# Rotary attention: 64-column value products for a pair of heads in one PSUM bank, key sums by their own products, unrolled batches

## Chip, cores and metric

The kernel runs on one core of one Trainium2 chip. The metric is the device time of one execution in microseconds (us), lower is better. The engines are PE (TensorE), DVE (VectorE), ACT (ScalarE), POOL (GpSimd) and SP (SyncE, which issues DMAs). Each works through its own queue in order; semaphores tie the queues together.

## What is computed

The program is a chain of residual blocks over x of 4 batches x 512 tokens x 256: a mixture of experts (8 experts), rotary attention, the experts again, a float8 feed-forward, windowed attention and the feed-forward again. Only the rotary attention is changed. It has 16 query heads of 16 columns and 4 key/value heads with values of 64 columns:

```python
qkv = x @ W_attn
q, k = _apply_rope(q, sin, cos), _apply_rope(k, sin, cos)
scores = jnp.einsum("bkgqd,bkld->bkgql", qg, k) / D_K ** 0.5
probs = jax.nn.softmax(scores, axis=-1)
ctx = jnp.einsum("bkgql,bkle->bkgqe", probs, v)
return ctx @ W_out + b_out
```

## The kernel before

`rotary_attention_phase` (lines 592 to 1161) works on one batch at a time. The 16 heads form 8 pairs; the two heads of a pair, f = 0 and 1, use different key/value heads and lie on two halves of the partitions (0 to 63 and 64 to 127) in `qst`, `kst`, `qA`, `qB` and `ksT`. A pair takes one "slot" of the order that `slot(p)` (line 614) writes out by hand; PE, ACT and DVE all walk this one list, each picking out its own work. NT = 4 tiles of 128 tokens make a batch.

The items of a slot, and their lines on PE:

- `T TB p` and `T TA p` (line 1104): four transposes of a pair's queries into the bank `T_ps`, which ACT copies to `qB` or `qA` (line 865). `T_ps` is a single bank: every T and Y waits until the last use of it was taken away (`bank`, line 1070).
- `A p j` (line 1127): the first scores of query tile j, one float32r product for each head of the pair, 48 rows each. DVE reduces both to their maxima (line 974) into `M`; after j = 3 it writes the negated maxima as two more columns of the queries (lines 953 and 954). There is one pair of banks, so A j waits for the reduction of j - 1.
- `S p f k` (line 1137): scores again, keys on the partitions, in a ring of three banks. ACT takes the exponential into `PT` (line 904).
- `V p f k` (line 1146): float32 products of `V` (128 columns: 64 of values and 64 of ones) with `PT`, four per head, into bank f of `V_ps`. The ones give the sums of the softmax on the other 64 partitions. PE starts the values of a head while the rest of its exponentials run, spread between other items.
- DVE normalises each head by itself (`normalise`, line 957): a transpose of the sums, a reciprocal, a transpose back, and a product into `cf`, all on 64 partitions. ACT rounds `cf` to `cT_h` (line 883, `context_hi`), POOL makes the rest `cT_l` (line 816, `context_lo`).
- `Y half i` (line 1116): the output product of two token tiles from four pairs, 24 products; DVE adds it to X (line 986).
- `T F n` and `T K n`: the projections of the next batch (F0 and F1 transposes, F2 to F9 products, even ones with 320 columns of queries and keys, odd ones with 256 of values) and the transposes of its keys. Beside F0 and F1, DVE makes the low half (line 945, `split_lo`).

Rotation and the key and query columns of the next batch are made on POOL (lines 741 to 785), those of the first batch on DVE. ACT copies the values from `qkv` to `V` (line 876). The first and the last batch are written out, the two between run in a loop (`sequences`, line 713, `Fori`). The statistics and the normalised rows of the next batch are worked on DVE in slots 0 and 1. Before the slots there is a prologue for the first batch; the expert rows of the block ahead are gathered by POOL into `cT_l` and added on DVE (line 558) in the first slots.

Of the kernel before, what the change touches and what calls it, by code (L numbers as in the profile page):

```python
# [17 lines left out]
P = 128  # L18
D = 256
KD = D // P  # L20
# [571 lines left out]
def rotary_attention_phase(nc, sems, tag, glob, n_batch, W_attn, W_out, b_out, cos_sin, y_dram):  # L592
# [20 lines left out]

    def slot(p):

        def pair(kind, q, *rest):  # L620
            return (kind, q % PAIRS, *rest, q // PAIRS)
# [12 lines left out]
    def is_first(b):  # L634
        return isinstance(b, int) and b == 0

    def is_last(b):
        return isinstance(b, int) and b == n_batch - 1

    fillers = [*range(KD), *range(KD, NF, 2), *range(KD + 1, NF, 2)]  # L640
    prologue = [("T", f"F{n}", 0) for n in fillers] + [("T", n, 0) for n in ("K0", "TA0", "TA1")]
    prologue += [("A", 0, j, 0) for j in range(NT)]
    every = [x for p in range(PAIRS) for x in slot(p)]
    epilogue = [("V", PAIRS - 1, 1, k, -1) for k in range(NT)] + [("Y", 1, i, -1) for i in range(2)]

    def order(b):

        return [x for x in every if not (x[-1] == 1 and is_last(b)) and not (x[-1] == -1 and is_first(b))]

    ahead_names = [x[1] for x in every if x[0] == "T" and x[-1] == 1]  # L650

    def uses(items):
        return [x[1] for x in items if x[0] == "T"]

    def use(b, name):

        if name in ahead_names:
            if is_first(b):
                return uses(prologue).index(name)
            b = b - 1  # L660
        return len(uses(prologue)) + len(uses(every)) * b + uses(order(b)).index(name)

    def y_use(b, half, i):
        return NT * b + 2 * half + i

    with ExitStack() as stack:
# [4 lines left out]
        wo_raw = mem.sb("wo_raw", [P, PAIRS, D], F32)  # L671
# [11 lines left out]
        qkv = mem.sb("qkv", [P, NT, NQK + NV], F32)  # L683
        turn = mem.sb("turn", [P, NH + NKV, 2, HALF], F32)
        straight = mem.sb("straight", [P, NH + NKV, DK], F32)
        rope = mem.sb("rope", [P, NT, NH + NKV, DK], F32)
        V = mem.sb("V", [P, NT, NKV, 2 * DV], F32)
        qst = mem.sb("qst", [P, NT, 2, G, 2, SW], F32R)
# [5 lines left out]
        PT = mem.sb("PT", [P, 2, NT, L], F32)  # L694
        sumT = mem.sb("sumT", [P, L], F32)
# [12 lines left out]
            "wa_in wo_in b_in cs_in wa_hi wo_hi w_lo mvs rsd xn xlo xb vst stq stk tt tev "  # L708
            "ones rot a mx mcol sT ex pv cfd chi clo y res met met_pool dve pool").split()}

        block = stack.enter_context(nc.Block())

        def sequences(eng, body):

            body(0)
            with eng.Fori(1, n_batch - 1) as b:
                body(b)
            body(n_batch - 1)
# [12 lines left out]
        def filler_bank(of, n):  # L731

            turn = fillers.index(n) % 3 if is_first(of) else 0
            return V_ps[:, turn - 1, :] if turn else T_ps[:, :]

        def first_scores(of, p, j):

            return S_ps if is_first(of) and p == 0 and j % 2 else A_ps


        def rotate(eng, ops, own, b, j):

            eng.wait_ge(s["tev"], use(b, f"F{KD + 2 * j}") + 1)
            src = qkv[:, j, 0:NQK].rearrange("p (h f c) -> p h f c", f=2, c=HALF)
            flat = qkv[:, j, 0:NQK].rearrange("p (h c) -> p h c", c=DK)
# [7 lines left out]
            for A in range(2):  # L753
                h = slice(2 * G * A, 2 * G * (A + 1))
                own.mark(ops.tensor_tensor(rope[:, j, h, :].rearrange("p (i f) c -> p f i c", f=2),
                                                 straight[:, h, :].rearrange("p (f i) c -> p f i c", f=2),
                                                 turned[:, h, :].rearrange("p (f i) c -> p f i c", f=2), ALU.add))
            ops.tensor_tensor(rope[:, j, NH:, :], straight[:, NH:, :], turned[:, NH:, :], ALU.add).then_inc(s["rot"], 1)

        def key_columns(eng, ops, own, b, j):  # L760

# [3 lines left out]
            if not is_first(b):  # L765
                eng.wait_ge(s["tt"], use(b - 1, "K1") + 1)
# [1234 lines left out]
```

## Time and profile before

| what | value |
|---|---|
| three runs, median (lowest to highest) | 1595.82 us (1593.87 to 1597.61) |
| profiled execution, from its first to its last instruction | 1593.5 us |
| part of it in the rotary attention | about 205 to 732 us |
| instructions | 23906 |

The profiled execution is one of its own; its time is the span, 2.3 us below the median of the runs. In the timeline, each line gives the start (us from the start of the span), the time until the end of the last instruction merged into the line, the engine, line, operation, output and inputs by their names in the program, shapes and count; in brackets the idle time before it and what ended it. For matmuls the rows give the rows and columns of the array in use (48*128, 128*128). Matmuls are pipelined and their ends are modelled, so the time between starts says more than a length.

### The profile page before, as it was taken

How to read it: one execution, taken by the hardware profiler on the slowest of the kernel's cores; microseconds unless marked ns; L12 is line 12 of the kernel's file. 1: busy time of each engine (PE TensorE's matmuls, PEld its weight loads, DVE VectorE, ACT ScalarE, POOL GpSimd, SP SyncE). 2: the span in 40 equal slices, each digit the busy share in tenths (PEclk: the TensorE clock that was granted, in tenths of full speed). 3: DMA queues.
4: the chain of work that ended last, by engine and by line, in shares of the span. 5: the costliest groups of instructions: out<-in, count | busy, mean ns of one | idle time of the engine just before them, and what ended most of it. 6: DMA issues, size and time to landing. Idle time of an engine off the chain costs nothing. (4 is left out here: it accounts for less than half of the span.)

```text
span 1593.5 us, 23906 instructions
## 1 busy us (share of the span) xinstructions
PE 1407.6 (88%) x7992; PEld 1093.4 (69%) x8028; DVE 995.1 (62%) x1961; ACT 690.8 (43%) x1611; POOL 528.1 (33%) x503
## 2 busy tenths in 40 slices
PE   5799748999999999998569938979999999999898
PEld 5799634455455455447569936858899989899777
DVE  6445478667767776766595666746555555556465
ACT  2344324444443444441325413436555555555453
POOL 5455351331331241103635616454211111112153
PEclk9999858999999999996789977989999999999999
DMA  7444120000000000003435312012000000000101
GB/s 271 151 142 146 51 66 1 0 1 1 1 1 0 0 0 1 1 1 126 151 107 171 97 34 99 1 53 67 14 1 1 1 2 1 1 1 1 64 15 40
DMA packets 51269, 75.02 MB, mean 47 GB/s; under 512 B 4033, under 2 KB 42081, under 8 KB 51169
## 3 DMA queue, kind: packets, MB, share of 16 engines
q1 hardware_dynamic: 48096, 65.30, 12.4%
q0 software_dynamic: 3072, 8.39, 1.6%
q8 instruction: 62, 1.02, 0.3%
q14 instruction: 39, 0.31, 0.1%
HBM read 57.17 MB, written 16.52 MB: 46 GB/s over the span
## 5 line engine op out<-in xcount | busy, mean ns | idle before, releaser
L1146 PE MATMUL gqa_V_ps<-gqa_PT,gqa_V 128*128 128x512 f32 x512 | 261.9, 624 | 0.0
L974 DVE TENSOR_REDUCE gqa_M<-gqa_A_ps 128x2 f32<-128x1024 f32 x126 | 153.6, 1219 | 65.7 <-PE gqa_A_ps L1127 64.7
L904 ACT ACTIVATE gqa_PT<-gqa_S_ps 128x512 f32<-128x512 f32 x256 | 135.5, 598 | 73.9 <-PE gqa_S_ps L1137 72.0
L1349 POOL TENSOR_TENSOR win_E<-win_E,win_inverse 128x512 f32<-128x512 f32 x64 | 66.6, 1041 | 303.3 <-DVE win_inverse L1472 303.3
L1387 ACT ACTIVATE win_E<-win_S_ps,win_negmax 128x128 f32<-128x128 f32 x256 | 90.5, 365 | 129.5 <-DVE win_negmax L1468 129.5
L1146 PEld LDWEIGHTS gqa_V_ps<-gqa_PT,gqa_V 128*128 128x128 f32 x512 | 84.9, 191 | 89.0 <-issue 73.6
L322 ACT ACTIVATE moe_hg<-moe_bank 128x320 f32<-128x320 f32 x128 | 56.0, 438 | 164.5 <-PE moe_bank L516 98.1
L277 POOL TENSOR_TENSOR moe_wi_l<-moe_wi_raw,moe_wi_h 128x2048 fp32r<-128x2048 f32 x16 | 73.8, 4610 | 134.4 <-ACT moe_wi_h L308 134.4
L527 PE MATMUL moe_bank<-moe_wo_h,moe_h_h 128*128 128x256 f32 x384 | 110.2, 287 | 0.0
L527 PE MATMUL moe_bank<-moe_wo_h,moe_h_l 128*128 128x256 f32 x384 | 108.7, 283 | 0.0
L527 PE MATMUL moe_bank<-moe_wo_l,moe_h_h 128*128 128x256 f32 x384 | 108.6, 283 | 0.0
L1766 POOL TENSOR_TENSOR ffn_f_l<-ffn_f,ffn_f_h 128x512 fp32r<-128x512 f32 x48 | 62.3, 1300 | 85.8 <-ACT ffn_f_h L1789 85.8
L816 POOL TENSOR_TENSOR gqa_cT_l<-gqa_cf,gqa_cT_h 128x512 fp32r<-128x512 f32 x32 | 40.8, 1276 | 147.7 <-ACT gqa_cT_h L883 147.7
L516 PE MATMUL moe_bank<-moe_xs_h,moe_wi_h 128*128 128x320 f32 x256 | 63.7, 332 | 26.3 <-ACT moe_hg L322 22.4
L1542 PE MATMUL win_S_ps<-win_kT_h,win_qT_h 128*128 128x128 f32 x256 | 79.4, 310 | 1.5 <-DVE win_qT_l L1463 1.5
L280 POOL TENSOR_TENSOR moe_wo_l<-moe_wo_raw,moe_wo_h 128x2048 fp32r<-128x2048 f32 x16 | 76.1, 4758 | 0.0
L1472 DVE RECIPROCAL win_inverse<-win_sums 128x4 f32<-128x4 f32 x64 | 11.4, 178 | 100.7 <-ACT win_E L1387 100.7
L527 PEld LDWEIGHTS moe_bank<-moe_wo_h,moe_h_h 128*128 128x128 f32 x384 | 73.5, 192 | 0.9
L1127 PEld LDWEIGHTS gqa_A_ps<-gqa_ksT,gqa_qA 48*128 48x128 f32 x252 | 24.3, 188 | 72.1 <-issue 54.1
L527 PEld LDWEIGHTS moe_bank<-moe_wo_l,moe_h_h 128*128 128x128 f32 x384 | 73.7, 192 | 0.0
L1127 PE MATMUL gqa_A_ps<-gqa_ksT,gqa_qA 48*128 48x512 f32 x252 | 64.8, 509 | 10.0 <-DVE gqa_M L974 5.4
L527 PEld LDWEIGHTS moe_bank<-moe_wo_h,moe_h_l 128*128 128x128 f32 x384 | 73.6, 192 | 0.0
(285 smaller groups left out, 3988.4 us busy)
## 6 DMA issues: line engine op xcount, KB each, us to landing
moe_wi_raw<-in_L_ffn_wi SPq DMA_DIRECT2D x16, 1024.0 KB, 5.4
moe_wo_raw<-in_L_ffn_wo SPq DMA_DIRECT2D x16, 1024.0 KB, 8.6
moe_xg<-slots SPq DMA_DIRECT2D x16, 256.0 KB, 7.7
expert_rows<-moe_ys SPq DMA_DIRECT2D x16, 256.0 KB, 2.2
slots<-moe_h_l SPq DMA_DIRECT2D x5, 512.0 KB, 8.6
all_X<-in_L_attn_x SPq DMA_DIRECT2D x4, 512.0 KB, 5.6
win_raw<-in_L_attn_Wo SPq DMA_DIRECT2D x8, 256.0 KB, 2.9
win_raw<-in_L_attn_Wq SPq DMA_DIRECT2D x6, 256.0 KB, 3.1
```

What stands on the lines that cost most here:

```text
L277: nc.gpsimd.tensor_tensor(wi_l[:, j], wi_raw[:, j], f32(wi_h[:, j]), ALU.subtract).then_inc(s["wi_lo"], 1)
L280: nc.gpsimd.tensor_tensor(wo_l[:, j], wo_raw[:, j], f32(wo_h[:, j]), ALU.subtract).then_inc(s["wo_lo"], 1)
L516: last = nc.tensor.matmul(hp[c % HRING][:, 0:CAP], a[:, j, k, c * P:(c + 1) * P], b[:, k, :], start=(i == 0), stop=(i == len(steps) - 1))
L527: last = nc.tensor.matmul(yp[i][:, 0:D], a[:, c, t0:t0 + P], b[:, j, c, :], start=(c == 0 and n == 0), stop=(c == KF - 1 and n == 2))
L904: nc.scalar.activation(PT[:, f, k, :], S_ps[:, n % SRING, :], ACT.Exp, scale=SCALE).then_inc(s["ex"], 1)
L974: nc.vector.tensor_reduce(M[:, j, p, :], first_scores(b + o, p, j)[:, 0:2, 0:L], AX.X, ALU.max).then_inc(s["mx"], 1)
L1127: ins = nc.tensor.matmul(first_scores(of, p, j)[:, f, 0:L], qA[r, p % 2, j * P:(j + 1) * P], ksT[r, p // G, :], start=True, stop=True)
L1146: ins = nc.tensor.matmul(V_ps[:, f, 0:L], V[:, k, 2 * (p // G) + f, :], PT[:, f, k, :], start=(k == 0), stop=(k == NT - 1))
L1349: nc.gpsimd.tensor_tensor(E[:, t % 2, :, :], E[:, t % 2, :, :], inverse[:, t % 2, :].unsqueeze(2).to_broadcast([P, BLK * PAIRS, KEYS]), AL ...
L1387: ins = nc.scalar.activation(E[:, t % 2, i, :], S_ps[:, t % 2, i, :], ACT.Exp, bias=negmax[:, t % 2, i:i + 1], scale=SCALE, accum_out=sums ...
L1542: ins = nc.tensor.matmul(out, lhs(a, k), rhs(c, k), start=(n == 0 and not accumulate), stop=accumulate or n == len(work) - 1, skip_group_c ...
L1766: nc.gpsimd.tensor_tensor(f_l[:, c % 2, i, :], f[:, i % 2, :], f32(f_h[:, c % 2, i, :]), ALU.subtract).then_inc(s["flo"], 1)
```

## The change

`slot(g)` now counts pairs through all batches (g = 0 to 31), and every engine walks one unrolled list; there is no loop over batches. Values keep 64 columns: the two heads' products go to partitions 0 to 63 and 64 to 127 of one bank, g % 2, in two groups of four (key tiles 0, 1 and 2, 3), heads alternating. The sums are made apart: POOL adds neighbouring exponentials (`add_keys`, two additions for each half), and a product with a tile of ones (`U`, four products) sums them into the other bank. DVE normalises the pair in one go, on 128 partitions, in two pieces: `R` (transpose, reciprocal, transpose) and `C` (the product into `cf`). S runs through the key tiles with the heads alternating. `V`, `qst` have two copies (by batch), the projected values go from PSUM to `V` without a stop in `qkv`, `query_columns` works by token tile instead of by pair and moves to slots 3 to 6 on POOL, `wo_raw` lies in the tile of the added exponentials, and the output products Y of the second half move from slots 0 and 1 of the next batch to slots 4 and 5. `H` is the copy to `cT_h`, `I` and `N` the statistics and rows of the next batch.

```diff
-    def slot(p):
-        ahead = [pair("A", p + 1, j) for j in range(NT)]
-        prev = [pair("V", p - 1, 1, k) for k in range(NT)]
-        refill = ("T", f"TA{(p + 2) % PAIRS}", (p + 2) // PAIRS)
-        extra = {0: ([], [("T", "K1", 0)], [("Y", 1, 0, -1)]), 1: ([("Y", 1, 1, -1)], [("T", "F0", 1)], []),
-                 2: ([("T", "F1", 1)], [("T", "F2", 1)], []), 6: ([("T", f"F{NF - 1}", 1)], [("Y", 0, 0, 0)], []), 7: ([("T", "K0", 1)], [("Y", 0, 1, 0)], [])}
-        x = extra[p] if p in extra else ([("T", f"F{2 * p - 3}", 1)], [("T", f"F{2 * p - 2}", 1)], [])
-        steps = prev[0:1] + [("T", f"TB{p}", 0)] + prev[1:2] + [ahead[0]] + [("S", p, 0, k, 0) for k in range(3)] + prev[2:4] + [ahead[1]]
-        steps += x[0] + [("S", p, 0, 3, 0), ("S", p, 1, 0, 0), ("S", p, 1, 1, 0), ("V", p, 0, 0, 0), ("V", p, 0, 1, 0), refill]
-        steps += [ahead[2], ("S", p, 1, 2, 0), ("S", p, 1, 3, 0), ("V", p, 0, 2, 0)] + x[1] + [ahead[3], ("V", p, 0, 3, 0)]
-        return steps + x[2]
+    def slot(g):
+        b, p = g // PAIRS, g % PAIRS
...
+        x0, x1 = {0: (turned(b, "K1"), []),
+                  1: (turned(b + 1, "F0"), turned(b + 1, "F1")),
+                  2: (turned(b + 1, "F2"), turned(b + 1, "F4")),
+                  3: (turned(b + 1, "F6"), turned(b + 1, "F8")),
+                  4: (rows(b - 1, 1, 0), turned(b + 1, "F3")),
+                  5: (rows(b - 1, 1, 1), turned(b + 1, "F5")),
+                  6: (turned(b + 1, "F7", "F9"), rows(b, 0, 0)),
+                  7: ([], rows(b, 0, 1))}[p]
+        late = [("V", g - 1, 1)] if g else []
+        steps = ([("H", g - 2)] if g > 1 else []) + late
+        steps += (turned(b + 1, "K0") if p == PAIRS - 1 else []) + [("T", b, f"TB{p}")] + ahead(0)
+        if p == 0:
+            steps += [("I", b + 1, 0)]
+        steps += [("S", g, 0, 0), ("S", g, 0, 1), ("S", g, 1, 0)]
+        steps += ([("U", g - 1)] if g else []) + ahead(1) + ([("R", g - 1)] if g else [])
+        if p == 0:
+            steps += [("I", b + 1, 1)]
+        steps += [("S", g, 1, 1)] + x0 + [("S", g, 2, 0)]
+        c, q = (g + 2) // PAIRS, (g + 2) % PAIRS
+        steps += turned(c, f"TA{q}") + ahead(2) + [("S", g, 2, 1), ("V", g, 0)] + ahead(3)
+        if p == 0:
+            steps += [("N", b + 1)]
+        steps += ([("C", g - 1)] if g else []) + [("S", g, 3, 0), ("S", g, 3, 1)] + x1
+        return steps
...
+            def add_keys(g, i):
+                pool.wait_ge(s["ex"], 8 * g + 4 * i + 4)
+                if g:
+                    pool.wait_ge(s["us"], g)
+                for f in range(2):
+                    nc.gpsimd.tensor_tensor(PS[:, i, f, :], PT[:, f, 2 * i, :], PT[:, f, 2 * i + 1, :], ALU.add
+                                            ).then_inc(s["add"], 1)
...
+            for g in range(NP):
+                b, p = g // PAIRS, g % PAIRS
+                if g > 1:
+                    context_lo(g - 2)
+                if b + 1 < n_batch:
+                    if p == 2:
+                        add_bias(b + 1)
+                    if 3 <= p < 3 + NT:
+                        rotate(*here, b + 1, p - 3)
+                        key_columns(*here, b + 1, p - 3)
+                        query_columns(*here, b + 1, p - 3)
+                add_keys(g, 0)
+                if p == 0:
+                    deviations(b + 1)
+                add_keys(g, 1)
...
-            def normalise(b, p, f):
-                dve.wait_ge(s["pv"], NH * b + 2 * p + f + 1)
-                at, ones = slice(f * DV, (f + 1) * DV), slice((1 - f) * DV, (2 - f) * DV)
-                own.link(nc.vector.transpose(sumT[at, :], V_ps[ones, f, :]))
...
+            def reciprocals(g):
+                dve.wait_ge(s["us"], g + 1)
+                nc.vector.transpose(sumT[:, :], V_ps[:, (g + 1) % 2, :]).then_inc(s["sumt"], 1)
+                dve.wait_ge(s["sumt"], g + 1)
+                own.link(nc.vector.reciprocal(inverse[:, :, 0:1], sumT[:, :].rearrange("p (n c) -> p n c", c=32)[:, :, 0:1]))
+                own.mark(nc.vector.transpose(rec[:, :].rearrange("p (n c) -> p n c", c=32),
+                                             inverse[:, :, 0:1].to_broadcast([P, L // 32, 32])))
+            def context(g):
+                own.wait()
+                dve.wait_ge(s["pv"], 2 * g + 2)
+                if g > 1:
+                    dve.wait_ge(s["clo"], g - 1)
+                nc.vector.tensor_tensor(cf[:, g % 2, :], V_ps[:, g % 2, :], rec[:, :], ALU.mult).then_inc(s["cfd"], 1)
...
-                        ins = nc.tensor.matmul(V_ps[:, f, 0:L], V[:, k, 2 * (p // G) + f, :], PT[:, f, k, :],
-                                               start=(k == 0), stop=(k == NT - 1))
+            def values(g, half):
+                b, p = g // PAIRS, g % PAIRS
+                pe.wait_ge(s["ex"], 8 * g + 4 * half + 4)
+                if half == 0:
+                    pe.wait_ge(s["tev"], turn_of(b, f"F{NF - 1}") + 1)
+                    wait(pe, s["sumt"], g)
+                for k in (2 * half, 2 * half + 1):
+                    for f in range(2):
+                        ins = nc.tensor.matmul(V_ps[f * DV:(f + 1) * DV, g % 2, 0:L], V[:, b % 2, k, 2 * (p // G) + f, :],
+                                               PT[:, f, k, :], start=(k == 0), stop=(k == NT - 1))
+                ins.then_inc(s["pv"], 1)
+            def key_sums(g):
+                wait(pe, s["cfd"], g)
+                for i in range(2):
+                    pe.wait_ge(s["add"], 4 * g + 2 * i + 2)
+                    for f in range(2):
+                        ins = nc.tensor.matmul(V_ps[f * DV:(f + 1) * DV, (g + 1) % 2, 0:L], ones[:, :], PS[:, i, f, :],
+                                               start=(i == 0), stop=(i == 1))
+                ins.then_inc(s["us"], 1)
```

The last batch's slots are followed by an epilogue: H, the second half of the last values, U, R, C, H and the two remaining Y.

## Rows read from the trace of the kernel before

**Rows 1.** The page: span, and PE's busy time, share and instructions.

```profile
span 1593.5 us, 23906 instructions
PE 1407.6 (88%) x7992; PEld 1093.4 (69%) x8028; DVE 995.1 (62%) x1961; ACT 690.8 (43%) x1611; POOL 528.1 (33%) x503
```

**Rows 2.** Timeline of ACT: the copies of qB, one per slot, at several places.

```profile
238.78 0.60 ACT L865 ACTIVATE gqa_qB<-gqa_T_ps 128x512 fp32r<-128x512 f32 x1 [6.08 <-PE gqa_T_ps L1056]
...
360.66 0.60 ACT L865 ACTIVATE gqa_qB<-gqa_T_ps 128x512 fp32r<-128x512 f32 x1 [5.57 <-PE gqa_T_ps L1056]
...
423.44 0.60 ACT L865 ACTIVATE gqa_qB<-gqa_T_ps 128x512 fp32r<-128x512 f32 x1 [2.73 <-PE gqa_T_ps L1056]
437.72 0.60 ACT L865 ACTIVATE gqa_qB<-gqa_T_ps 128x512 fp32r<-128x512 f32 x1 [2.73 <-PE gqa_T_ps L1056]
...
484.08 0.60 ACT L865 ACTIVATE gqa_qB<-gqa_T_ps 128x512 fp32r<-128x512 f32 x1 [5.68 <-PE gqa_T_ps L1056]
...
677.30 0.60 ACT L865 ACTIVATE gqa_qB<-gqa_T_ps 128x512 fp32r<-128x512 f32 x1 [2.57 <-PE gqa_T_ps L1056]
690.03 0.60 ACT L865 ACTIVATE gqa_qB<-gqa_T_ps 128x512 fp32r<-128x512 f32 x1 [2.58 <-PE gqa_T_ps L1056]
705.75 0.60 ACT L865 ACTIVATE gqa_qB<-gqa_T_ps 128x512 fp32r<-128x512 f32 x1 [5.57 <-PE gqa_T_ps L1056]
```

**Rows 3.** Timeline of PE in a slot without extra turns.

```profile
677.10 1.02 PE L1146 MATMUL gqa_V_ps<-gqa_PT,gqa_V 128*128 128x512 f32 x2
...
679.19 1.99 PE L1146 MATMUL gqa_V_ps<-gqa_PT,gqa_V 128*128 128x512 f32 x4
681.10 0.50 PE L1127 MATMUL gqa_A_ps<-gqa_ksT,gqa_qA 48*128 48x512 f32 x2
681.44 0.63 PE L1137 MATMUL gqa_S_ps<-gqa_qB,gqa_ksT 50*128 50x512 f32 x3
682.00 1.98 PE L1146 MATMUL gqa_V_ps<-gqa_PT,gqa_V 128*128 128x512 f32 x4
...
685.08 0.50 PE L1127 MATMUL gqa_A_ps<-gqa_ksT,gqa_qA 48*128 48x512 f32 x2 [0.66 <-ACT gqa_qA L865]
685.42 0.62 PE L1137 MATMUL gqa_S_ps<-gqa_qB,gqa_ksT 50*128 50x512 f32 x2
```

**Rows 4.** Timeline of DVE in the same slot.

```profile
681.21 0.71 DVE L962 STREAM_TRANSPOSE gqa_sumT<-gqa_V_ps 64x512 f32<-64x512 f32 x1 [1.11 <-PE gqa_V_ps L1146]
681.96 0.25 DVE L963 RECIPROCAL gqa_inverse<-gqa_sumT 64x16 f32<-64x16 f32 x1
682.24 0.71 DVE L964 STREAM_TRANSPOSE gqa_rec<-gqa_inverse 64x512 f32<-64x512 f32 x1
682.98 0.69 DVE L966 TENSOR_TENSOR gqa_cf<-gqa_V_ps,gqa_rec 64x512 f32<-64x512 f32 x1
683.71 1.23 DVE L974 TENSOR_REDUCE gqa_M<-gqa_A_ps 128x2 f32<-128x1024 f32 x1
685.62 1.23 DVE L974 TENSOR_REDUCE gqa_M<-gqa_A_ps 128x2 f32<-128x1024 f32 x1 [0.69 <-PE gqa_A_ps L1127]
```

**Rows 5.** Two lines of the program: count, length in ns (least/median/most), first and last start.

```profile
L1146 PE MATMUL gqa_V_ps<-gqa_PT,gqa_V x512: 592/592/1220, 242.7 to 720.2; 128*128 128x512 f32 x171
...
L953 DVE TENSOR_SCALAR gqa_qst<-gqa_M x32: 174/183/3941, 233.4 to 704.6; 128x8 fp32r<-128x8 f32 x32
```

**Rows 6.** Groups by line, 205 to 725 us: busy us, mean ns, idle us before.

```profile
L986 DVE TENSOR_TENSOR all_X<-all_X,gqa_T_ps 128x512 f32 (+1 forms) x14 | 9.6, 684 | 27.0 <-PE gqa_T_ps L1116 26.9
...
L816 POOL TENSOR_TENSOR gqa_cT_l<-gqa_cf,gqa_cT_h 128x512 fp32r<-128x512 f32 x32 | 40.8, 1276 | 147.7 <-ACT gqa_cT_h L883 147.7
```

**Rows 7.** Timeline of PE, 705 to 707 us: the transposes of TB and the first S.

```profile
705.09 0.63 PE L1056 MATMUL gqa_T_ps<-all_ident,gqa_qst 128*128 128x128 f32 x4
...
706.50 0.97 PE L1137 MATMUL gqa_S_ps<-gqa_qB,gqa_ksT 50*128 50x512 f32 x3
```

**Rows 8.** Timeline of ACT in the slot of rows 3: the two exponentials behind the S of 685.42.

```profile
685.86 1.09 ACT L904 ACTIVATE gqa_PT<-gqa_S_ps 128x512 f32<-128x512 f32 x2 [0.80 <-PE gqa_S_ps L1137]
```

More of the change, by code:

```diff
@@ L646, in order @@
[L646 to L661, printed above, removed]
@@ L663, in y_use, with ahead, turned, rows @@
-    def y_use(b, half, i):
+    NP = PAIRS * n_batch
+    def slot(g):
+        b, p = g // PAIRS, g % PAIRS
+        def ahead(j):
+            return [("A", g + 1, j)] if g + 1 < NP else []
+        def turned(c, *names):
+            return [("T", c, n) for n in names] if c < n_batch else []
+        def rows(c, half, i):
+            return [("Y", c, half, i)] if c >= 0 else []
+        x0, x1 = {0: (turned(b, "K1"), []),
[22 more added lines that the diff above has]
+        return steps
@@ new lines, in rotary_attention_phase @@
+    fillers = [*range(KD), *range(KD, NF, 2), *range(KD + 1, NF, 2)]
+    prologue = [("T", 0, f"F{n}") for n in fillers] + [("T", 0, n) for n in ("K0", "TA0", "TA1")]
+    prologue += [("A", 0, j) for j in range(NT)]
+    epilogue = [("H", NP - 2), ("V", NP - 1, 1), ("U", NP - 1), ("R", NP - 1), ("C", NP - 1), ("H", NP - 1)]
+    epilogue += [("Y", n_batch - 1, 1, i) for i in range(2)]
+    every = prologue + [x for g in range(NP) for x in slot(g)] + epilogue
+    turns = [x[1:] for x in every if x[0] == "T"]
@@ L664, in y_use, with turn_of, y_turn @@
+    def turn_of(b, name):
+        return turns.index((b, name))
+    def y_turn(b, half, i):
         return NT * b + 2 * half + i
@@ L754, in rotate @@
                 h = slice(2 * G * A, 2 * G * (A + 1))
[L755 to L758, printed above, removed]
@@ L794, in _ @@
             nc.gpsimd.memset(f32(kst[:, :, :, KA:KB]), 1.0).then_inc(s["ones"], 1)
-            start = own.n
-            STEPS = NT * (5 + 1) + PAIRS
             here = (pool, nc.gpsimd, own)
@@ L997, in _ @@
                 own.mark(nc.vector.bn_stats(stats[:, j, :], X[:, j, :]))
-            statistics(0, begun=True)
-            normalise_rows(0)
-            run(0, prologue[:NF])
+            rows_statistics(nc, dve, own, s, X, 0, stats, mv, veps, begun=True)
+            rows_normalise(nc, dve, s, X, 0, mv, rstd, xn, 1)
             here = (dve, nc.vector, own)
-            dve.wait_ge(s["cs_in"], 16)
-            dve.wait_ge(s["ones"], 4)
-            for j in range(NT):
-                rotate(*here, 0, j)
-                key_columns(*here, 0, j)
@@ new lines, in project @@
+            def project(b, half, i):
+                pe.wait_ge(s["w_lo"], 2)
+                for j in (2 * i, 2 * i + 1):
+                    out = T_ps[:, (j % 2) * D:(j % 2 + 1) * D]
+                    for q in range(G):
+                        p = G * half + q
+                        if j % 2 == 0:
+                            pe.wait_ge(s["clo"], PAIRS * b + p + 1)
+                        for n, (a, c) in enumerate(PARTS):
+                            ins = nc.tensor.matmul(out, cT[a][:, p, j * P:(j + 1) * P], wo[c][:, p, :],
+                                                   start=(q == n == 0), stop=(q == G - 1 and n == 2))
+                ins.then_inc(s["y"], 1)
@@ new lines, in _ @@
+            for item in every:
+                what, *at = item
+                if what == "T" and at[1][0] == "F" and at[0] == 0:
+                    wait(pe, s["tev"], turn_of(*at) - 2)
+                elif what in "TY":
+                    bank(*last)
+                if what in "TY":
+                    last = item
+                if what == "T":
+                    if tuple(at) == (0, "TB0"):
+                        pe.wait_ge(s["ones"], 4)
+                    turned(*at)
+                elif what == "Y":
+                    project(*at)
+                elif what == "A":
+                    scores_to_compare(*at)
+                elif what == "S":
+                    scores(*at)
+                elif what == "V":
+                    values(*at)
+                elif what == "U":
+                    key_sums(*at)
```

458 lines of the change are left out of this document (178 added, 280 removed).

## Prediction

> **What bounds the kernel now.** I read the page first: the span is 1593.5 us and PE is busy for 88% of it [rows 1]. The three runs shown have a median of 1595.82 us; the sum below is made against the profiled execution, and its difference is then added to that median. Next I read the copies of qB on ScalarE, one per pair of heads, as a clock for the attention's 32 slots [rows 2]. A slot that carries nothing but attention lasts 12.73 us (677.30 to 690.03). One with two projection turns takes 14.28, one with an output turn Y 15.72, so a Y turn costs 2.99. The two batches of the loop last 123.42 each (360.66 to 484.08), and the batch ahead of the loop 121.88 (238.78 to 360.66). The extra turns simply add up, which is how a bound engine looks. The timeline of PE in the plain slot confirms it [rows 3]: the products follow one another, and the only wait is 0.66 us ahead of one first-score product. That wait is put down to ScalarE, but the reduction before it ended at 684.94 [rows 4], 0.14 us earlier, so VectorE ended it. PE bounds this stage, with VectorE close behind.
>
> **What the slot spends on values.** A float32 product appears as two records, 16 records per slot (512 in all), each at least 592 ns long [rows 5]. Two in a row last 1.02, so a record takes PE 0.43; four between score products take 1.91 (679.19 to 681.10), so entering and leaving cost 0.19 [rows 3]. Eight products cost 6.9 of the 12.73 us.
>
> **Part 1, 64-column products and sums of their own.** Per slot there are now 12 products, in three groups of four (values, values, sums), each alternating the two heads. No matmul of this stage in the trace uses half of the columns, so a group is bounded from both sides. Without overlap it costs 8 x 0.43 + 0.19 = 3.63. With both heads wholly side by side it costs 4 x 0.43 + 0.19 = 1.91. The nearest rows are the first scores, whose two products lie on separate halves of the rows: both are over in 0.50, and the next product starts after 0.34 [rows 3]. Halves do run together there. But a value product is two records on the same half, and PE takes records in order: head 0's second waits for its first, and head 1's first, which comes behind it, starts with it. That leaves five record times: 5 x 0.43 + 0.19 = 2.34, which I take. Three groups are 7.0, where eight full products cost 6.9: no work is saved here.
>
> The Trainium skill (TensorE: Matmul & The Clock Gate, Measured speedup vs the span model) lets products on different tiles of the array take the time of one, plus about 4 ns per tile. The first scores agree with it; by it a group would be 1.91 and the sum below would come out near 1579, the first rival.
>
> **Part 2, one normalisation per pair.** Two chains of 0.71 + 0.25 + 0.71 + 0.69 = 2.36 us become one [rows 4]. The residual on 128 partitions x 512 takes 0.684, against 0.69 for the product on 64 [rows 4, 6], so 128 partitions cost no more. VectorE saves 2.36 per slot. It lies beside PE, except that VectorE's order now fixes new waits.
>
> **Part 3, the new order, walked from the start of V(g-1,1).** The group ends at 2.34. TB follows. From TB's first transpose to the first S is 1.41 (705.09 to 706.50) [rows 7], since nothing but one A stands between: S at 3.75. Three S on both heads take 0.56 (681.44 to 682.00) [rows 3], so sums start at 4.31 and A(1) at 6.65. Its reduction starts 0.54 later and takes 1.23 [rows 3, 4]: 8.42. Then VectorE transposes the sums (0.71), which V(g,0) waits for, because the sums sit in its bank: with 0.14 for the semaphore V(g,0) starts at 9.27. A(2) waits for the reduction too (8.56), and with its S ends at the same moment. V(g,0) ends at 11.61, A(3) takes 0.34, and two S start at 11.95. Their exponentials begin 0.44 later and take 1.09 [rows 3, 8]; V(g,1) now waits for all eight, so the next slot starts at 13.62. The second reduction ends at 11.4, in time for A(3). A plain slot thus goes from 12.73 to 13.62. PE waits 0.5 for qB, about 0.6 for the reduction and 1.3 for the last exponential.
>
> **Part 4, the extra turns.** In the place before the last exponentials a projection turn is free (it fits in 1.3) and a Y costs 1.45. In the place after A(1) a turn is paid in full, and its copy out of the single bank T_ps is no longer covered, since one S follows instead of five products. Slots of a middle batch, from p = 0: 15.35 (K1, and the statistics that now follow the sums on VectorE make the next reduction 1.8 late); 17.3 (the late context product holds ScalarE's context copy, which is queued ahead of qB's: 0.7; F0 waits for the split behind the sums: 3.0); 14.4; 14.4; 16.65 and 16.65 (Y, then the residual behind the sums); 17.05 (two turns and a Y); 16.45 (K0 ahead of TB 1.4, Y 1.45). The sum is 128.25, against 123.42: +4.8 for each of the two. The first batch has no Y at p = 4 and 5 and comes to about 122, level with 121.88. The last I put at +4.5.
>
> **Part 5, the rest.** GpSimd gets four additions per slot. Not shown in this form; the nearest row is the subtraction of two 128 x 512 tiles, 1.28 us [rows 6]. The second pair of additions ends 2.6 us into the slot, and the sums start at 4.31: hidden, with 1.7 to spare. Behind them are the low part of the context (1.28) and rotation with wider key and query columns, some 5.5 in four slots. GpSimd is done at 9.5, the first additions at 12.1, under 13.6. It then runs twice as long per slot; VectorE's small columns operation takes 183 ns at the median and 3941 at worst, when a long GpSimd operation runs [rows 5]; the columns have about 2 us to spare. The copies of V on ScalarE go: off the path, nothing. The loop: a slot inside it is 14.28, the plain 12.73 plus its two turns, so it cost nothing. At the end the sums, their additions and one normalisation stand in a row: 2.6 + 1.9 + 2.4 instead of 0.9 + 0.6 + 2.4, +3. The start: query columns per tile come ahead of the keys' transposes, partly under the split of the output weights: +1.
>
> **Sum.** 2 x 4.8 + 0 + 4.5 + 3 + 1 = +18, or 1595.8 + 18 = 1614 us. With its errors of order and waits (0.3 us in 32 slots is 10 us) I give this case 1600 to 1640.
>
> **Rivals.** First, whole overlap (faster): head 1's first record starts with head 0's first. Place: the three groups. Price: 0.43 off two groups in plain slots (VectorE's reduction covers the third) and off three where a turn stands ahead, about 1.1 x 31 = -35: 1579. For it: the first scores. Against: two records of one product on one half. It decides once a group is below 2.1 us. Chance 0.22.
>
> Second, no overlap: +1.29 per group, and no wait of the walk absorbs it: 3.8 x 31 = +118, 1732 us. For it: no half-column matmul here. Against: the halves of rows. Chance 0.17.
>
> Third, the additions on GpSimd are stretched by VectorE and the sums wait: from 2.1 us each; at 2.5 it is 0.8 x 32 = +26, 1640. Chance 0.06, inside the range.
>
> **How the numbers follow.** The forecast has 0.55. A measurement can tell about 0.2%, 3.2 us. Faster: the first rival (nearly all of its 0.22) and an overestimated walk (0.05): 0.27. Same: 0.07. Slower: the rest of the forecast, rivals two and three: 0.66. The range goes from below the first rival, 1568, to 1670, for a group whose weight loads are partly bare; it leaves out no overlap.
>
> **What would show it.** Right: pairs of value records of different heads that start together one record late; groups of about 2.3; plain slots of 13.6 with an idle PE ahead of V(g,1), released by ScalarE; VectorE some 75 us less busy; 17 us at p = 1. Wrong: plain slots under 12.7, or groups of 1.9 or 3.6; sums that wait for GpSimd.

## The result and the profile after

The changed kernel takes 1586.41 us (median of 4 runs, 1585.31 to 1589.71) against 1596.43 of the kernel before beside it: a ratio of 0.9946, with a 95% interval of 0.9931 to 0.9962. It is faster by 0.54%, where 1614 us was forecast. The first rival of the prediction came true.

The page, to be held against [rows 1]:

```profile
span 1588.0 us, 23534 instructions
PE 1364.4 (86%) x8284; PEld 1048.6 (66%) x8284; DVE 938.3 (59%) x1817; ACT 688.2 (43%) x1547; POOL 679.4 (43%) x583
```

PE is 43 us less busy, DVE 57 less and POOL 151 more, while the span is only 5.5 shorter. So time has gone from busy rows into idle ones. The copies of qB on ACT are again the clock of the slots [rows 2]:

```profile
242.34 0.60 ACT L869 ACTIVATE gqa_qB<-gqa_T_ps 128x512 fp32r<-128x512 f32 x1 [6.09 <-PE gqa_T_ps L1010]
...
361.24 0.60 ACT L869 ACTIVATE gqa_qB<-gqa_T_ps 128x512 fp32r<-128x512 f32 x1 [1.81 <-PE gqa_T_ps L1010]
377.16 0.58 ACT L869 ACTIVATE gqa_qB<-gqa_T_ps 128x512 fp32r<-128x512 f32 x1
394.32 0.60 ACT L869 ACTIVATE gqa_qB<-gqa_T_ps 128x512 fp32r<-128x512 f32 x1 [0.70 <-PE gqa_T_ps L1010]
...
482.64 0.60 ACT L869 ACTIVATE gqa_qB<-gqa_T_ps 128x512 fp32r<-128x512 f32 x1 [1.74 <-PE gqa_T_ps L1010]
...
606.65 0.60 ACT L869 ACTIVATE gqa_qB<-gqa_T_ps 128x512 fp32r<-128x512 f32 x1 [1.76 <-PE gqa_T_ps L1010]
...
634.25 0.60 ACT L869 ACTIVATE gqa_qB<-gqa_T_ps 128x512 fp32r<-128x512 f32 x1
646.53 0.60 ACT L869 ACTIVATE gqa_qB<-gqa_T_ps 128x512 fp32r<-128x512 f32 x1
```

A plain slot (634.25 to 646.53) lasts 12.28 us; before it was 12.73, forecast 13.62. The first batch lasts 118.90, the middle ones 121.40 and 124.01. The first two slots of a middle batch stand out, with 15.93 and 17.16 (361.24 to 394.32). The timeline of PE in a plain slot, which answers to [rows 3], shows why it is short:

```profile
633.55 0.66 PE L1010 MATMUL gqa_T_ps<-all_ident,gqa_qst 128*128 128x128 f32 x4
...
634.90 0.72 PE L1079 MATMUL gqa_S_ps<-gqa_qB,gqa_ksT 50*128 50x512 f32 x3 [0.26 <-ACT gqa_qB L869]
635.55 1.94 PE L1099 MATMUL gqa_V_ps<-gqa_PS,gqa_ones 128*64 128x512 f32 x8
637.42 0.50 PE L1069 MATMUL gqa_A_ps<-gqa_ksT,gqa_qA 48*128 48x512 f32 x2
...
639.33 0.50 PE L1069 MATMUL gqa_A_ps<-gqa_ksT,gqa_qA 48*128 48x512 f32 x2 [0.59 <-DVE gqa_M L919]
...
640.00 1.94 PE L1090 MATMUL gqa_V_ps<-gqa_PT,gqa_V 128*64 128x512 f32 x8
642.09 0.49 PE L1069 MATMUL gqa_A_ps<-gqa_ksT,gqa_qA 48*128 48x512 f32 x2 [0.15 <-DVE gqa_M L919]
...
643.97 1.94 PE L1090 MATMUL gqa_V_ps<-gqa_PT,gqa_V 128*64 128x512 f32 x8 [1.07 <-ACT gqa_PT L877]
645.84 0.55 PE L1010 MATMUL gqa_T_ps<-all_ident,gqa_qst 128*128 128x128 f32 x3
```

A group of four products is eight records, and PE's next work starts 1.87 us after the group's start (643.97 to 645.84). In the trace the records start in pairs, 6 ns apart (643.971 and 643.977), and pair follows pair after 0.43 to 0.48. That is the whole overlap: 4 x 0.43 + 0.15. The waits of the walk are all there: 0.26 for qB, 0.59 for the reduction, 1.07 for the last exponentials. A fourth, that the walk did not have, stands ahead of A(3): 0.15 for the second reduction.

The same walk with groups of 1.87 gives 13.62 - 3 x 0.47 = 12.21, and 12.28 was measured. The nearness is in part luck. With the shorter groups V(g,0) ends at 10.20, but the walk's second reduction only at 11.4 - 0.94 = 10.46, so A(3) starts at 10.60 and the walk really comes to 12.6. In the trace A(3) starts at 10.41 (642.09, counted from the group at 631.68), and the last exponentials come 0.1 sooner than the walk has them.

Taken through the sum without that wait, 31 slots x 1.41 are 44 us at most, and 1614 becomes 1570. The measured median lies 16 above that, and the profiled execution, whose own time is 1589.71, some 20. By stretch of the two profiled executions (from first copies of qB, the last residual of the attention and the end of the span):

| us | before | after | forecast, with groups of 1.87 |
|---|---|---|---|
| start to first qB | 238.78 | 242.34 | 239.8 |
| batch 0 | 121.88 | 118.90 | 110.7 |
| batch 1 | 123.42 | 121.40 | 117.0 |
| batch 2 | 123.39 | 124.01 | 117.0 |
| batch 3 to the last residual | 126.47 | 124.53 | 122.7 |
| the unchanged rest | 859.56 | 856.82 | 859.6 |

Up to the last residual the changed kernel exceeds it by 24 us (less 2.7 in the rest, which nothing in the change explains). Of the 3.6 at the start, 1.0 lies ahead of the attention, whose first rows are normalised at 205.07 before and at 206.11 now. The excess does not stand in the plain slots, but at the start and, for the most part, in the first two slots of each batch. This is the timeline of PE in those two slots of batch 1:

```profile
372.36 3.60 PE L1090 MATMUL gqa_V_ps<-gqa_PT,gqa_V 128*64 128x512 f32 x8 [1.15 <-ACT gqa_PT L877]
...
377.80 0.73 PE L1079 MATMUL gqa_S_ps<-gqa_qB,gqa_ksT 50*128 50x512 f32 x3 [0.82 <-ACT gqa_qB L869]
378.45 1.94 PE L1099 MATMUL gqa_V_ps<-gqa_PS,gqa_ones 128*64 128x512 f32 x8
...
384.43 0.63 PE L1010 MATMUL gqa_T_ps<-all_ident,gqa_qst 128*128 128x128 f32 x4 [2.35 <-issue]
...
385.64 3.22 PE L1090 MATMUL gqa_V_ps<-gqa_PT,gqa_V 128*64 128x512 f32 x8
```

Two groups take 3.60 and 3.22 in place of 1.94. The busy times by window (length, then PE, PEld, DVE, ACT, POOL, then the granted clock) tell why: 0.51 and 0.57 stand where the group is long, that is nearly all of it at the 1.2 GHz level, and 1.00, the 2.4 GHz level, between them.

```profile
372.40:375.80 3.40, 3.40 (x8) 0.66 (x8) 3.37 (x6) 0.00 (x0) 2.48 (x2) 0.51 0.02 5
378.50:380.30 1.80, 1.80 (x9) 0.44 (x8) 0.00 (x0) 1.41 (x3) 0.11 (x1) 1.00 0.00 0
385.70:388.70 3.00, 3.00 (x9) 0.59 (x8) 1.06 (x1) 0.60 (x1) 0.00 (x0) 0.57 0.00 0
```

Ahead of the second PE had idled 2.35 us, waiting for a split on VectorE; ahead of the first 1.15. So in these two places a wait is paid twice: as idle time, and as 1.3 to 1.7 us in the group behind it. It is not so everywhere: in the plain slot above a wait of 1.07 stands ahead of a group of 1.94. In the whole trace seven of the 96 groups are long, 3.11 to 3.68, together some 11 us over 1.94.

The granted clock of the whole attention says the same. From the first copy of qB to the last residual it is 0.98 before and 0.95 in the changed kernel; 0.03 of 489 us are some 15 us of full clock, an estimate of the most that this can cost. For a stretch of 123 us, most of the third batch, in the kernel before and in the changed one (windows as above):

```profile
477.00:600.00 123.00, 118.62 (x479) 63.02 (x480) 87.88 (x132) 55.04 (x116) 35.71 (x69) 1.00 0.00 0
...
477.00:600.00 123.00, 109.71 (x542) 52.26 (x540) 75.19 (x99) 54.91 (x100) 73.48 (x85) 0.96 0.00 1
```

VectorE in the same stretch (timeline of DVE):

```profile
373.60 2.39 DVE L585 TENSOR_SCALAR gqa_xn<-all_X,all_mv,all_rstd 128x256 f32<-128x256 f32 x4
375.92 0.68 DVE L940 TENSOR_TENSOR gqa_cf<-gqa_V_ps,gqa_rec 128x512 f32<-128x512 f32 x1
...
382.01 0.71 DVE L929 STREAM_TRANSPOSE gqa_sumT<-gqa_V_ps 128x512 f32<-128x512 f32 x1
...
383.68 0.65 DVE L913 TENSOR_TENSOR gqa_xt_l<-gqa_T_ps,gqa_xt_h 128x512 fp32r<-128x512 f32 x1
```

The context product (375.92) waits behind the normalised rows, and the split (383.68) behind the transposed sums. On 128 partitions the transposition and the context product cost what 64 cost before [rows 4], as Part 2 had it. Two lines of the program, as [rows 5] (length in ns, least, median, most), and ahead of the second the same operation in the kernel before:

```profile
L818 POOL TENSOR_TENSOR gqa_PS<-gqa_PT x128: 1257/1274/1318, 246.4 to 712.7; 128x512 f32<-128x512 f32 x128
```

```profile
L954 DVE SCALAR_TENSOR_TENSOR gqa_qst<-gqa_M,gqa_qst x32: 173/175/445, 237.3 to 704.8; 128x8 fp32r<-128x8 f32 x32
...
L924 DVE SCALAR_TENSOR_TENSOR gqa_qst<-gqa_M,gqa_qst x32: 173/1220/1258, 240.9 to 699.3; 128x8 fp32r<-128x8 f32 x32
```

GpSimd's additions cost 1.27 us, as forecast. The second of VectorE's two small columns operations now takes nearly the length of one of them.

### The profile page after: what moved, and what is told of

It reads as the page before. It is cut to its first block and busy times, and to the rows that moved or that the text cites. A ratio compares the mean times of both kernels' runs of the same rounds, so it can differ in the third digit from the quotient of the medians.

```text
span 1588.0 us, 23534 instructions
## 1 busy us (share of the span) xinstructions
PE 1364.4 (86%) x8284; PEld 1048.6 (66%) x8284; DVE 938.3 (59%) x1817; ACT 688.2 (43%) x1547; POOL 679.4 (43%) x583
## 5 line engine op out<-in xcount | busy, mean ns | idle before, releaser
L818 POOL TENSOR_TENSOR gqa_PS<-gqa_PT 128x512 f32<-128x512 f32 x128 | 160.7, 1277 | 187.5 <-ACT gqa_PT L877 184.5
L877 ACT ACTIVATE gqa_PT<-gqa_S_ps 128x512 f32<-128x512 f32 x256 | 141.3, 597 | 157.4 <-PE gqa_S_ps L1079 155.9
L1090 PE MATMUL gqa_V_ps<-gqa_PT,gqa_V 128*64 128x512 f32 x512 | 132.9, 642 | 14.5 <-ACT gqa_PT L877 14.0
L1079 PE MATMUL gqa_S_ps<-gqa_qB,gqa_ksT 50*128 50x512 f32 x256 | 75.5, 441 | 11.2 <-ACT gqa_qB L869 11.2
L1090 PEld LDWEIGHTS gqa_V_ps<-gqa_PT,gqa_V 128*64 128x64 f32 x512 | 32.4, 142 | 75.1 <-issue 52.1
```

The costliest lines, as they stand in the source:

```text
L818: nc.gpsimd.tensor_tensor(PS[:, i, f, :], PT[:, f, 2 * i, :], PT[:, f, 2 * i + 1, :], ALU.add).then_inc(s["add"], 1)
L877: nc.scalar.activation(PT[:, f, k, :], S_ps[:, n % SRING, :], ACT.Exp, scale=SCALE).then_inc(s["ex"], 1)
L1079: nc.tensor.matmul(S_ps[:, n % SRING, 0:L], ksT[r, p // G, k * P:(k + 1) * P], qB[r, p % 2, :], start=True, stop=True).then_inc(s["sT"], 1)
L1090: ins = nc.tensor.matmul(V_ps[f * DV:(f + 1) * DV, g % 2, 0:L], V[:, b % 2, k, 2 * (p // G) + f, :], PT[:, f, k, :], start=(k == 0), stop= ...
```

## The experiments

The ratios are against the kernel before on the same chip, with 95% intervals. The changed kernel stands at 0.9946.

**Head after head.** In a group, the products of head 0 first:

```diff
-                for k in (2 * half, 2 * half + 1):
-                    for f in range(2):
+                for f in range(2):
+                    for k in (2 * half, 2 * half + 1):
```

(and the same two loops exchanged in the sums, behind one wait for all four additions.)

> Same products and same output, but inside each group of four the two of head 0 come first and then the two of head 1. Theory (a product runs beside the next one in order where the two lie on different column halves): only the border of the two heads overlaps, so three product times remain: a group of about 2.7 us in place of 1.87, three groups in each of 32 slots less what the waits of the slot absorb: +45 to +80 us, 1630 to 1668. Rival (each column half works off its own queue, whatever the order): groups stay at 1.9 and the time at 1586. Rival (nothing runs side by side, a 64-column product is simply half as dear): 1586 too, to be told from the second by the next run.

Measured: 1587.12 us, 0.9944 (0.9925 to 0.9963). The timeline of PE:

```profile
640.29 1.94 PE L1090 MATMUL gqa_V_ps<-gqa_PT,gqa_V 128*64 128x512 f32 x8
```

The order does not matter, so the theory of neighbours falls. The records still start in pairs, now 14 ns apart (640.295 and 640.309) in place of 6. That fits head 1's first product being taken two products further down the program and started at once.

**One half.** All four products of a group on one column half:

```diff
-  matmul(V_ps[f * DV:(f + 1) * DV, g % 2, 0:L], ..., start=(k == 0), stop=(k == NT - 1))
+  matmul(V_ps[half * DV:(half + 1) * DV, g % 2, 0:L], ..., start=(k % 2 == f == 0), stop=(k % 2 == f == 1))
-  matmul(V_ps[f * DV:(f + 1) * DV, (g + 1) % 2, 0:L], ..., start=(i == 0), stop=(i == 1))
+  matmul(V_ps[i * DV:(i + 1) * DV, (g + 1) % 2, 0:L], ..., start=(f == 0), stop=(f == 1))
```

> All four products of a group now write one column half (values of the first two key tiles and first sums the lower, the others the upper), so that no two neighbours of a group lie on different halves; the sums over heads and keys that make the output the attention are left out, the number and size of the products stays. Theory (overlap of the halves makes the gain): a group takes 8 x 0.43 + 0.19 = 3.6 us, +1.7 in three groups of 32 slots, less what waits absorb: +120 to +165 us, 1706 to 1751. Rival (a 64-column product costs half by its size alone): 1586, groups of 1.9.

Measured: 1681.30 us, 1.0545 (1.0526 to 1.0564), 95 us above the changed kernel. The timeline of PE in a plain slot:

```profile
711.65 1.95 PE L1099 MATMUL gqa_V_ps<-gqa_PS,gqa_ones 128*64 128x512 f32 x8
...
716.11 3.65 PE L1090 MATMUL gqa_V_ps<-gqa_PT,gqa_V 128*64 128x512 f32 x8
...
721.60 3.65 PE L1090 MATMUL gqa_V_ps<-gqa_PT,gqa_V 128*64 128x512 f32 x8 [1.17 <-ACT gqa_PT L877]
```

The two groups of values take 3.65, their records one by one, and 3.58 from their start to PE's next work: 64 columns alone save nothing, the overlap does. My text had the sums wrong: they put two products on the lower half and the next two on the upper, so a group has both halves, and at 1.95 it runs as a pair again, across four products in the order lower, lower, upper, upper. With the run before this is settled: each half works off its own products and does not wait for the other's. Two groups in place of three explain why 95 came instead of 120: 31 slots x 2 x 1.71 are 106, less what waits absorb.

**No additions.** GpSimd's four additions and the waits for them left out:

```diff
-                add_keys(g, 0)
                 if p == 0:
                     deviations(b + 1)
-                add_keys(g, 1)
```

(and the waits of PE and ScalarE for them.)

> GpSimd's four additions per slot are left out; the sums read a buffer that is filled once. Theory (the additions are hidden; what they stretch on VectorE, the small columns operation from 0.28 to 1.15 us, has slack ahead of the next turn TB): within 5 us of 1586. Rival (the stretched columns operation holds up TB, 0.9 us in each slot): 25 us faster, 1561. Rival of the prediction (the sums wait for the additions): 10 us or more faster, with a wait of the sums on GpSimd in the trace of the changed kernel, which I did not see.

Measured: 1577.89 us, 0.9892 (0.9874 to 0.9910): 8.5 below the changed kernel, between the two figures. Plain slots stay at 12.28 to 12.30, so there the additions are hidden, and so is the stretched columns operation. That is back to

```profile
L921 DVE SCALAR_TENSOR_TENSOR gqa_qst<-gqa_M,gqa_qst x32: 173/175/177, 238.9 to 683.4; 128x8 fp32r<-128x8 f32 x32
```

(lengths of one line, as above). The profiled execution is the shortest of the six (1566.50, 11 below their median), so its stretches cannot be added up to 8.5; in it the gain lies at the start (2.0) and in the first two slots of the batches. In the first of batch 1, 13.88 in place of 15.93, the four normalised rows take 1.38 in place of 2.39, and the group of values behind them is back at 1.94. So the additions do hold up VectorE, and in this trace it costs time only where VectorE has a long row of work.

**The loop.** The kernel before with the batch loop of this phase written out:

```diff
-            body(0)
-            with eng.Fori(1, n_batch - 1) as b:
-                body(b)
-            body(n_batch - 1)
+            for b in range(n_batch):
+                body(b)
```

> The kernel before with its batch loop in this phase written out, nothing else. Theory (the loop cost nothing): 1593 to 1599, no difference that can be measured. Rival (the loop's starts and ends on four engines cost 1 to 3 us each of two turns, and that is part of the gain of the change): 3 to 6 us faster, near 1590.

Measured: 1593.57 us, 0.9990 (0.9976 to 1.0003). The interval holds no difference, as Part 5 said. It also holds 3 us, so a small part of the gain is not excluded.

**Scores early.**

```diff
-  ... ahead(2) + [("S", g, 2, 1), ("V", g, 0)] + ahead(3)
+  ... ahead(2) + [("S", g, 2, 1), ("S", g, 3, 0), ("S", g, 3, 1), ("V", g, 0)] + ahead(3)
...
-  steps += ([("C", g - 1)] if g else []) + [("S", g, 3, 0), ("S", g, 3, 1)] + x1
+  steps += ([("C", g - 1)] if g else []) + x1
```

> The last two score products of a slot stand ahead of the first group of values instead of behind the fourth first-score product, so that the last exponentials run beside that group. Theory (PE's order sets the time, and the wait of about 1.1 us ahead of the second group of values lies on the path): that wait falls to under 0.3 us; 14.0 us of it stand between 205 and 725 us, of which a part comes back as a wait for VectorE's reductions: 8 to 20 us faster than the changed kernel, 1566 to 1578. Rival (the slot is by now held by VectorE's four reductions and the normalisation, and the wait only changes its place): within 3 us of 1586.

Measured: 1575.57 us, 0.9879 (0.9864 to 0.9893), 11 below the changed kernel. The timeline of PE:

```profile
629.95 0.65 PE L1079 MATMUL gqa_S_ps<-gqa_qB,gqa_ksT 50*128 50x512 f32 x3
630.53 1.94 PE L1090 MATMUL gqa_V_ps<-gqa_PT,gqa_V 128*64 128x512 f32 x8
632.40 0.50 PE L1069 MATMUL gqa_A_ps<-gqa_ksT,gqa_qA 48*128 48x512 f32 x2
632.84 1.94 PE L1090 MATMUL gqa_V_ps<-gqa_PT,gqa_V 128*64 128x512 f32 x8
```

The wait ahead of V(g,1) is gone, and the plain slot is 11.43. The wait that the walk foresaw was real and on the path.

**F0 early.** In the second slot, the turn F0 ahead of the sums:

```diff
-  steps += [("S", g, 0, 0), ("S", g, 0, 1), ("S", g, 1, 0)]
+  steps += [("S", g, 0, 0), ("S", g, 0, 1), ("S", g, 1, 0)] + (x0 if p == 1 else [])
...
-  steps += [("S", g, 1, 1)] + x0 + [("S", g, 2, 0)]
+  steps += [("S", g, 1, 1)] + (x0 if p != 1 else []) + [("S", g, 2, 0)]
```

> In the second slot of the first three batches the first turn of the next batch's rows (F0) moves ahead of the sums, so that VectorE splits it before it transposes the sums. Theory (the 2.35 us that PE waits there for the split, and the 1.3 to 1.7 us of the group behind it at the lower clock, are both on the path): 7 to 12 us faster, 1574 to 1579. Rival (only the wait itself goes, since the next wait sets the clock back all the same, or the split delays the reduction): 0 to 5 us faster.

Measured: 1570.47 us, 0.9843 (0.9825 to 0.9862), 16 below the changed kernel and more than expected. In the profiled execution (1577.6, the longest of the five) the second slots of batches 0 and 2 take 13.64 and 13.60 in place of 18.82 and 19.68. In batch 1 it is still 16.53, by the wait that the next run removes:

```profile
366.13 1.94 PE L1090 MATMUL gqa_V_ps<-gqa_PT,gqa_V 128*64 128x512 f32 x8 [1.15 <-ACT gqa_PT L877]
...
371.57 1.22 PE L1079 MATMUL gqa_S_ps<-gqa_qB,gqa_ksT 50*128 50x512 f32 x3 [2.49 <-ACT gqa_qB L869]
...
373.77 3.68 PE L1099 MATMUL gqa_V_ps<-gqa_PS,gqa_ones 128*64 128x512 f32 x8
```

A wait of 2.49, and a group of 3.68 behind it. The first row is the same group behind the same 1.15 that took 3.60 in the changed kernel, and here takes 1.94. So a wait of that length does not decide the clock by itself; what does was not settled.

**Context first.**

```diff
+        steps += ([("C", g - 1)] if g else [])
         if p == 0:
             steps += [("N", b + 1)]
-        steps += ([("C", g - 1)] if g else []) + [("S", g, 3, 0), ("S", g, 3, 1)] + x1
+        steps += [("S", g, 3, 0), ("S", g, 3, 1)] + x1
```

> In the first slot of each batch VectorE multiplies the previous context by its reciprocals before it normalises the next batch's rows, not after. Theory (the late context holds ScalarE's context copy, and that holds the copy of qB of the second slot, which is queued behind it; PE waits 0.82 us there in one batch and 2.49 in the next, with groups at the lower clock behind): 2 to 7 us faster, 1579 to 1584. Rival (the reduction of the next slot, which still stands behind the normalisation, sets the same time): within 2 us.

Measured: 1580.34 us, 0.9905 (0.9890 to 0.9920), 6 below the changed kernel. Timeline of PE, the second slot of batch 1:

```profile
372.86 0.73 PE L1080 MATMUL gqa_S_ps<-gqa_qB,gqa_ksT 50*128 50x512 f32 x3 [0.25 <-ACT gqa_qB L870]
...
379.76 1.09 PE L1011 MATMUL gqa_T_ps<-all_ident,gqa_qst 128*128 128x128 f32 x4 [2.36 <-issue]
...
381.93 3.68 PE L1091 MATMUL gqa_V_ps<-gqa_PT,gqa_V 128*64 128x512 f32 x8
```

The wait for qB is back at 0.25 and the first slot at 13.67; the wait for F0's split stays, with the long group behind it.

**Halves normalised.** Each of the four operations of the normalisation on 64 partitions twice:

```diff
-  nc.vector.transpose(sumT[:, :], V_ps[:, (g + 1) % 2, :])
+  for f in range(2):
+      r = slice(f * DV, (f + 1) * DV)
+      nc.vector.transpose(sumT[r, :], V_ps[r, (g + 1) % 2, :])
```

(semaphores left out here; and so for the reciprocals, their transposition and the context product.)

> The normalisation of a pair of heads is done on 64 partitions twice, as the kernel before did it, everything else as changed. Theory (one chain in place of two lies beside PE for the most part, but its transposition of the sums stands between two reductions and ahead of the first group of values, so its second half is paid): VectorE 2.36 us busier per slot, V(g,0) and the reduction behind it later by 0.7 to 1.6 us: +15 to +45 us, 1601 to 1631. Rival (all of it lies beside PE): within 5 us of 1586.

Measured: 1663.61 us, 1.0438 (1.0418 to 1.0459), 77 above the changed kernel and far over the expectation. Timelines of DVE and of PE, a slot with no extra turn:

```profile
678.39 1.45 DVE L931 STREAM_TRANSPOSE gqa_sumT<-gqa_V_ps 64x512 f32<-64x512 f32 x2
...
681.98 1.22 DVE L919 TENSOR_REDUCE gqa_M<-gqa_A_ps 128x2 f32<-128x1024 f32 x1
```

```profile
679.99 1.94 PE L1100 MATMUL gqa_V_ps<-gqa_PT,gqa_V 128*64 128x512 f32 x8 [0.64 <-ACT gqa_PT L877]
683.35 0.50 PE L1079 MATMUL gqa_A_ps<-gqa_ksT,gqa_qA 48*128 48x512 f32 x2 [1.43 <-DVE gqa_M L919]
...
685.22 3.26 PE L1100 MATMUL gqa_V_ps<-gqa_PT,gqa_V 128*64 128x512 f32 x8 [1.14 <-ACT gqa_PT L877]
```

The chain stands between two reductions. The first group of values waits 0.64 for the transposition of the sums, which ends at 679.84 (the view names ScalarE, but the exponential that ends there is the fifth, and the group needs four), and PE waits 1.43 for the second reduction, in place of 0.15. The two add 1.92 to a plain slot, 60 us over 31 slots, where 0.7 to 1.6 a slot was priced. Then come the exponentials (1.14), and the group behind takes 3.26, a length that groups had at the lower clock above. In this trace 16 of the 96 groups are long, 24 us over 1.94 against 11, and the granted clock of the attention is 0.91. That was not priced at all.

**Keys first.** At the start, the key columns of all tiles ahead of the query columns:

```diff
                     for j in range(NT):
                         rotate(*here, 0, j)
                         key_columns(*here, 0, j)
+                    for j in range(NT):
                         query_columns(*here, 0, j)
```

> Ahead of the first slot VectorE builds the key columns of all four tiles first and the query columns of all four after them, as before the change; the rotated rows get a buffer per tile. Theory (the start lost 3.6 us because the keys' transposes waited for the query columns of four tiles): the first copy of qB 1.5 to 3.5 us earlier and the time 1.5 to 3.5 us shorter, 1583 to 1585. Rival (the start is held by VectorE's whole row of operations, which only changes its order, since the first turn of queries needs the last of them): first copy within 0.7 us of 242.3 and the time within 1 us of 1586.4.

Measured: 1585.76 us, 0.9934 (0.9921 to 0.9947); the first copy of qB at 241.73, 0.6 earlier. By the expectation's bounds the rival holds: the order of the columns is not what costs 3.6 us at the start. The traces say more. From the first normalised rows of the attention to the first copy of qB it is 33.7 us in the kernel before and 36.2 in the changed one, 35.2 in each of the eight other runs that share its start, 35.0 here, and 34.1 in the run with four moves below, which has the keys first too. In the changed kernel's trace one VectorE operation is held up by 3.1 us while GpSimd adds the bias:

```profile
220.81 3.67 DVE L747 TENSOR_TENSOR gqa_turn<-gqa_qk,gqa_cs 128x160 f32<-128x160 f32 x2
221.30 2.75 POOL L802 TENSOR_TENSOR all_X<-all_X,gqa_bias 128x256 f32<-128x256 f32 x4
```

Here too one is held so; in the other nine none is, and several are held by less. So the order seems to cost 1.1 us (35.2 against 34.1), and such a long hold about 1 more where it falls. No run varies the hold alone, so its share is not shown. The split of the output weights holds another operation by 1.5, but in the kernel before it held one by 3.8 [rows 5].

**Three moves, and four.** Scores early, F0 early and context first together; then with keys first too.

> The scores early, F0 early and the context ahead of the normalisation, together. Theory (three waits in different places of the slot, each on the path; they gave 10.8, 15.9 and 6.1 us alone): 26 to 33 us faster than the changed kernel, 1553 to 1560. Rival (F0 early and context first take away the same loss of clock in the second slot, so that part counts once): 18 to 25 us faster, 1561 to 1568.

> The three moves and the keys first. Theory: 1.5 to 3.5 us below the run with three moves. Rival: within 1 us of it.

Measured: 1555.06 us, 0.9754 (0.9735 to 0.9773), and 1553.25 us, 0.9731 (0.9719 to 0.9744). The three moves give 31 us together (11, 16 and 6 alone), so the theory holds: three waits at different places. With them the granted clock of the attention is back at 0.98, and two of the 96 groups are long. The fourth adds nothing that can be told. Either kernel beats both the one before, by 2.5 and 2.7%, and the changed one.

## Why the prediction was wrong

**Part 1** failed. Its step was "head 0's second waits for its first, and head 1's first, which comes behind it, starts with it", giving five record times, 2.34. The group measured 1.87. The premise that PE takes records in order does not hold across the column halves: head after head and one half show that each half only waits for its own. The lower bound, 1.91, was right. So was the page of the Trainium skill that I set aside (TensorE: Matmul & The Clock Gate, Measured speedup vs the span model): products on different tiles take the time of one, some 4 ns apart by it, 6 here. The first scores, my nearest row [rows 3], had said so too. I outweighed them with an argument on order that no row supported. The term was 0.47 too large in three groups of 31 slots: 44 us at most, against a whole forecast of +18.

**Part 2.** The durations were right (0.71 and 0.68 on 128 partitions). VectorE was to be some 75 us less busy and is 57: the halved chains save 75.6, but the held columns operation takes back 28; small items save the rest. "It lies beside PE" fits [rows 3, 4] for the kernel before, but undone in the new order it costs 77 us: the new order can only be had with the single chain.

**Part 3** had its three waits in the right places, 0.26, 0.59 and 1.07 where it put 0.5, 0.6 and 1.3. Scores early proves that the largest was on the path. With groups of 1.87 its plain slot comes to 12.6 with the wait for the second reduction, measured 12.28; that the plain subtraction gives 12.21 is in part luck.

**Part 4.** The same subtraction makes 13.0 of the third and fourth slots (measured 13.12 and 13.11) and 15.2 of the fifth and sixth (15.27). It makes 13.9 and 15.9 of the first two, measured 15.93 and 17.16 in batch 1, and 19.68 for the second in batch 2. The 3.0 at F0 was foreseen (2.35 came), and so was the late context product. The last two give 30.7 together, measured 31.54. What failed is that a wait cost only itself: the groups at the 1.2 GHz level, some 11 us in seven of them, were no term of the sum. The first slot also has the stretched rows of Part 5: without the additions it takes 13.88.

**Part 5.** The additions' price (1.27 against 1.28) and their slack in plain slots were right. But "hidden" missed that they hold up VectorE: 8.5 us, in the first two slots. The start of the attention cost 2.5 in the profiled execution and 1.5 in the eight other runs that share it, where 1 was forecast. The tail cost nothing: from the last copy of qB to the last residual it is 27.7 us, against 28.2 before; +3 was forecast. The loop was right, as far as the interval can tell.

**The rivals.** The first gave 1579, with a chance of 0.22; 1586.41 came, from its mechanism and less of its gain. That this time lies within the range from 1568 to 1670 is due to this rival alone, which the range was drawn to take in; the forecast's own case, 1600 to 1640, does not hold it. The second is excluded by the groups of 1.87; one half shows its mechanism, when the halves are not used together. The third did not happen: the sums wait for GpSimd nowhere.

Put together: eight full products of a slot cost 6.9, the three new groups 3 x 1.87 = 5.6. Over 32 slots that is 41 us of PE's time, an estimate that agrees with its busy time (43 less). Only 10 came. The rest went to the new waits, the lower clock behind some of them, and VectorE held up by GpSimd; the three moves, which only change the order, bring back 31. Without the overlap in two of the three groups the changed kernel loses 95 us. The 77 of the halves normalised is no gain over the kernel before, which in its plain slot had one wait, of 0.66 [rows 3]; it is what the new order would lose with them.

## What to carry to other kernels

When a bound on an engine's overlap rests on two ends, take the end that the nearest row shows, before an argument on order that no row shows. A reordering that takes work off the bound engine turns it into waits: find the wait that ends last in the slot, and move work that needs nothing into it, as the three moves do here for 31 us. And look in the trace at the clock of the groups behind a wait of PE before pricing the wait alone: here some ran at the lower clock, and what decides it is open.

## What the runs showed of the hardware

Products of 64 columns on different halves of the columns run side by side whatever their order within a group of four (1.87 from the group's start to PE's next work in both orders that ran); on one half they follow one another (3.58). The Trainium skill (TensorE: Matmul & The Clock Gate, The mechanism) has matrix products start strictly in program order; head after head contradicts it, since in that order a group could not end before six record times, 2.6 us, and the measurement decides.

Additions on GpSimd hold up VectorE operations of 128 x 8: 1220 ns at the median in place of 175, nearly the length of one addition (1274). The Trainium skill (SBUF — State Buffer, SBUF: two separate sides) has the two engines share a pair of ports, of which one holds the whole until its instruction is done; the two medians agree with it.
